# Graph attention layer: head 0 of four head groups transposed by VectorE in 32x32 blocks, with the blocks carried by DMA through DRAM

**Trace summary.** The page is one execution under the profiler, slowest core; times in us unless marked ns, Lnnn a source line. Parts: engine busy times, 40 slices in busy tenths (PEclk is TensorE's granted clock), DMA queues, the critical chain, the costliest instruction groups (busy, mean ns, idle before and its releaser), DMA issues.

```text
span 163.6 us, 3454 instructions; the slowest of 8 cores (161.9 to 163.6 us)
## 1 busy us (share of the span) xinstructions
PE 155.5 (95%) x1023; PEld 114.2 (70%) x1023; DVE 129.2 (79%) x331; ACT 120.0 (73%) x291; POOL 51.5 (31%) x92
## 2 busy tenths in 40 slices
PE   7899999997999999999999999999999999999960
PEld 2377789885656878567885779984499945867760
DVE  0447489798557999848988889989799997998793
ACT  3457479989969998877986868966779867995200
POOL 2004203103899582000330002940000783641112
PEclk9999999999999999999999999999999999999999
DMA  4797999993299002568549800002950012010022
GB/s 138 218 285 192 256 245 166 273 238 81 54 274 240 14 4 64 128 182 179 160 101 227 193 0 0 4 2 64 201 119 4 0 50 96 4 50 0 4 96 96
DMA packets 10674, 19.23 MB, mean 118 GB/s; under 512 B 1696, under 2 KB 4768, under 8 KB 10656
## 3 DMA queue, kind: packets, MB, share of 16 engines
q1 hardware_dynamic: 10656, 19.01, 46.6%
HBM read 8.00 MB, written 1.57 MB: 58 GB/s over the span
## 4 chain that ended last, share of the span: by engine, by line
PE 85%; ACT 4%; DMA 4%; DVE 2%; issue 2%; SPq 1%; POOLq 0%; POOL 0%; ACTq 0%; DVEq 0%
PE turn_bank L599 27%; PE chunk_bank L491 21%; PE o_bank L619 14%; PE score_bank L588 13%; DMA x_cols<-x_t 4%; PE score_bank L491 3%; PE chunk_bank L570 2%; PE score_bank L582 2%; PE o_bank L491 1%; ACT p_rows L717 1%; PE chunk_bank L545 1%; PE chunk_bank L522 1%; DVE kq_parts L832 1%; PE turn_bank L522 1%; ACT kq_parts L731 1%
## 5 line engine op out<-in xcount | busy, mean ns | idle before, releaser
L717 ACT ACTIVATE p_rows<-p_rows,neg_max 128x512 f32<-128x512 f32 x96 | 68.6, 717 | 8.5 <-DVE neg_max L810 8.0
L810 DVE CUSTOM_DVE_ANT_0 p_rows<-score_bank,adj_rows 128x512 f32<-128x512 f32 x96 | 63.5, 681 | 0.5 <-PE score_bank L588 0.5
L599 PEld LDWEIGHTS turn_bank<-ident,p_rows 128*128 128x128 f32 x384 | 45.7, 140 | 22.5 <-ACT p_rows L717 8.7
L599 PE MATMUL turn_bank<-ident,p_rows 128*128 128x128 f32 x384 | 59.0, 276 | 0.3 <-ACT p_rows L717 0.3
L765 ACT ACTIVATE pt<-turn_bank 128x512 f32<-128x512 f32 x50 | 29.6, 592 | 16.4 <-PE turn_bank L599 15.9
L588 PE MATMUL score_bank<-kq_stack 96*128 96x512 f32 x92 | 40.3, 438 | 0.6 <-DMA kq_stack<-kq_parts 0.6
L949 DVE COPY pt<-turn_bank 128x512 f32<-128x512 f32 x46 | 31.7, 689 | 10.3 <-PE turn_bank L599 9.6
L619 PE MATMUL o_bank<-pt,v_rows 128*32 128x512 f32 (+1 forms) x224 | 24.6, 540 | 0.0
L588 PEld LDWEIGHTS score_bank<-kq_stack 96*128 96x128 f32 x92 | 17.4, 189 | 2.1 <-issue 1.3
L717 ACT ACTIVATION_READ_ACCUMULATOR p_rows<-p_rows,neg_max 128x1 f32 x96 | 18.2, 190 | 0.0
L434 POOL TENSOR_TENSOR ot_lo<-o_cols,ot_hi 128x512 fp32r<-128x512 f32 x3 | 3.9, 1290 | 31.1 <-ACT ot_hi L756 31.1
(11 more groups left out here) (111 smaller groups left out, 208.6 us busy)
## 6 DMA issues: line engine op xcount, KB each, us to landing
kq_stack<-kq_parts SPq DMA_DIRECT2D x72, 128.0 KB, 3.8
adj_rows<-adj SPq DMA_DIRECT2D x8, 256.0 KB, 6.3
x_cols<-x_t SPq DMA_DIRECT2D x6, 256.0 KB, 8.3
resid<-x SPq DMA_DIRECT2D x2, 768.0 KB, 6.6
out<-resid SPq DMA_DIRECT2D x8, 192.0 KB, 1.9
pt<-w SPq DMA_DIRECT2D x6, 192.0 KB, 6.3
pt<-w SPq DMA_DIRECT2D x1, 576.0 KB, 8.4
resid<-w SPq DMA_DIRECT2D x1, 576.0 KB, 5.4
```

The lines of the kernel that those rows point to most:

```text
L599: last = pe.transpose(turn_bank[u % TURN_BANKS][:, m * P:(m + 1) * P], p_rows[:, u % SLOTS, m * P:(m + 1) * P], ident[:, :])
L717: nc.scalar.activation(p_rows[:, u % SLOTS, :], p_rows[:, u % SLOTS, :], ACT.Exp, bias=neg_max[:, u:u + 1], scale=-1.0, accum_out=row_sum[ ...
L810: nc.vector.tensor_tensor_reduce(p_rows[:, u % SLOTS, :], score_bank[u % SCORE_BANKS][:, :], adj_rows[:, t, :], -1.0, BIG, ALU.add, ALU.mi ...
```

**Old kernel.**

| what | value |
|---|---|
| time, median of 3 runs | 166.48 us (165.71 to 166.92) |
| profiled execution, its own time | 165.49 us |
| its span, slowest core | 163.6 us (161.9 to 163.6 over the cores) |
| granted clock of TensorE by core | 0.990 to 0.999 of full speed |
| busy: PE, DVE, ACT, POOL | 155.5, 129.2, 120.0, 51.5 us |
| first and last start of a unit's transposes on PE | 19.0 and 151.5 us, for 96 units |
| chain that ended last: PE's share | 85% |
| DMA: packets, bytes, mean rate | 10674, 19.23 MB, 118 GB/s |

**Computes.**

```python
q = (x @ Wq.T).reshape(B, N, 12, 32)          # N = 512, hidden 384
k = (x @ Wk.T).reshape(B, N, 12, 32)
v = (x @ Wv.T + bv).reshape(B, N, 12, 32)
a = jnp.einsum('bnhd,bmhd->bhnm', q, k) * SCALE + adj[:, None, :, :]
pad_mask = jnp.all(a == 0, axis=-1)
a = jnp.where(pad_mask[..., None], -jnp.inf, a)
a = jnp.nan_to_num(jax.nn.softmax(a, axis=-1))
o = jnp.einsum('bhnm,bmhd->bnhd', a, v).reshape(B, N, 384)
out = layernorm(x + o @ Wo.T + bo)
```

**Modification.** For head 0 of groups 1 to 4 (16 of the 96 units), VectorE transposes `p_rows` in 32x32 blocks into a staging tile (`resid[:, 1]`, later `x_cols`). For each pair of such units (one half of a group), four transfers write the blocks to a scratch tensor in DRAM, one for each 32 partitions, and one reads it back to `pt` so that each key has a partition of its own. TensorE has no transposes for these units, and ScalarE and VectorE have no evictions. The weighted sum of head 0 reads `pt` in runs of 32 elements and waits for the transfers. SyncE's transfers of `kq_stack`, `resid` and the second adjacency are put in the order of steps beside the new ones. `VECTOR_UNITS`, `PV_AT` and the chunks stay as they are; 11 of the 16 units are in `VECTOR_UNITS`.

```diff
+BY_DMA_GROUPS = range(1, 5)
+BY_DMA_HEADS = (0,)
+BLOCK = 32
+STACK_AT = {17: (0, 2), 31: (1, 0), 47: (1, 1), 66: (1, 2)}
+RESID_AT = {22: 0, 55: 1}
+ADJ_AT = {40: 0, 48: 1}
...
+def by_dma(u):
+    return u // UNITS_G in BY_DMA_GROUPS and unit(u)[3] in BY_DMA_HEADS
...
+        block_rows = nc.dram_tensor("block_rows", [len(BY_DMA_GROUPS) * HALVES, P // BLOCK, BLOCK, PER_HALF, P // BLOCK, NT * BLOCK], F32).ap()
...
+            def blocks_to_dram(h):
+                sp.wait_ge(blocks_turned, PER_HALF * dma_halves(h))
+                for r in range(P // BLOCK):
+                    of = stage(h)[r * BLOCK:(r + 1) * BLOCK, :].rearrange("i (n c e) -> i n c e", n=PER_HALF, c=P // BLOCK)
+                    to = scratch(h)[:, :, :, r].rearrange("c i n e -> i n c e")
+                    sp.dma_start(to, of).then_inc(blocks_out, 16)
+
+            def blocks_back(h):
+                sp.wait_ge(blocks_out, 16 * (P // BLOCK) * dma_halves(h))
+                if h >= PT_SLOTS:
+                    sp.wait_ge(pv_done, (h - PT_SLOTS) // HALVES + 1)
+                to = pt[:, h % PT_SLOTS, BY_DMA_HEADS[0]].rearrange("p m n -> p (m n)")
+                sp.dma_start(to, scratch(h).rearrange("c i n r e -> (c i) (n r e)")).then_inc(blocks_landed, 16)
...
-            load_resid(0)
-            stack(0, 2)
-            stack(1, 0, lambda: load_adj_half(1, 0))
-            load_resid(1)
-            load_adj_half(1, 1)
-            stack(1, 1)
-            stack(1, 2)
+            for s in range(TOTAL):
+                h, r = divmod(s, UNITS_H)
+                if h // HALVES in BY_DMA_GROUPS and r == 1:
+                    blocks_to_dram(h)
+                for first, (b, g) in STACK_AT.items():
+                    if s in range(first, first + 2 * A, 2):
+                        stack(b, g, ((s - first) // 2,))
+                if h // HALVES in BY_DMA_GROUPS and r == 3:
+                    blocks_back(h)
+                if s in RESID_AT:
+                    load_resid(RESID_AT[s])
+                if s in ADJ_AT:
+                    load_adj_half(1, ADJ_AT[s])
...
+                    wait(pe, blocks_landed, 16 * dma_halves(last_unit // UNITS_H))
...
+                    if G * b + g in BY_DMA_GROUPS and a in BY_DMA_HEADS:
+                        keys = pt[:, slots[0]:slots[1] + 1:slots[1] - slots[0], a].rearrange("p s m n -> p s (m n)")
+                        keys = keys.rearrange("p s (k m j) -> p s k m j", m=NT, j=BLOCK)[:, :, :, m, :]
...
-                turn_p(s)
+                if not by_dma(s):
+                    turn_p(s)
...
-                if s not in VECTOR_UNITS:
+                if not by_vector(s) and not by_dma(s):
...
-                wait(dve, turned, u + 1 - SLOTS)
+                if u >= SLOTS and not by_dma(u - SLOTS):
+                    dve.wait_ge(turned, turns(u - SLOTS))
+                if u >= SLOTS and by_dma(u - SLOTS):
+                    dve.wait_ge(blocks_turned, dma_takes(u - SLOTS))
...
+            def turn_blocks(u):
+                h, n2 = u // UNITS_H, unit(u)[4]
+                dve.wait_ge(exp_done, u + 1)
+                wait(dve, blocks_out, 16 * (P // BLOCK) * (dma_halves(h) - 1))
+                if u >= 2 * UNITS_G:
+                    dve.wait_ge(x_lo_by_pool, G)
+                p = p_rows[:, u % SLOTS, :].rearrange("p (m c i) -> p c m i", m=NT, i=BLOCK)
+                to = stage(h)[:, n2 * N:(n2 + 1) * N].rearrange("p (c m j) -> p c m j", m=NT, j=BLOCK)
+                nc.vector.transpose(to, p).then_inc(blocks_turned, 1)
...
                 if s + AHEAD < TOTAL:
                     row_max(s + AHEAD)
+                if by_dma(s):
+                    turn_blocks(s)
...
-                if s in VECTOR_UNITS:
+                if by_vector(s):
```

More of the change, by code:

```diff
@@ L118, in unit, with by_vector, turns, dma_takes @@
     return b, g, half, a, n2, half * PER_HALF + n2
+def by_dma(u):
+    return u // UNITS_G in BY_DMA_GROUPS and unit(u)[3] in BY_DMA_HEADS
+def by_vector(u):
+    return not by_dma(u) and u in VECTOR_UNITS
+def turns(u):
+    return sum(not by_dma(v) for v in range(u + 1))
 def vector_takes(u):
-    return sum(v <= u for v in VECTOR_UNITS)
+    return sum(by_vector(v) for v in range(u + 1))
 def scalar_takes(u):
-    return u + 1 - vector_takes(u)
+    return turns(u) - vector_takes(u)
+def dma_takes(u):
+    return u + 1 - turns(u)
+def turn_before(u):
+    return max((v for v in range(u) if not by_dma(v) and turns(v) == turns(u) - TURN_BANKS), default=None)
 def pv_pieces(step):
@@ L234, in build @@
         scores_done, max_done, exp_done = sem("scores_done"), sem("max_done"), sem("exp_done")
+        blocks_turned = sem("blocks_turned")
+        blocks_out, blocks_landed = sem("blocks_out"), sem("blocks_landed")
         turned, pt_by_vector, pt_by_scalar = sem("turned"), sem("pt_by_vector"), sem("pt_by_scalar")
@@ L259, in sum_cols, with stage, blocks, dma_halves @@
             return slice(halves[0] * HN, (halves[-1] + 1) * HN)
+        def stage(h):
+            tile = resid[:, 1].rearrange("p t d -> p (t d)") if h < 2 * HALVES else x_cols[:, :, :].rearrange("p t n -> p (t n)")
+            return tile[:, 0:PER_HALF * N]
+        def blocks(slots, a):
+            return pt[:, slots, a].rearrange("p m n -> p (m n)").rearrange("p (k m j) -> p k m j", m=NT, j=BLOCK)
+        def dma_halves(h):
+            return sum(x // HALVES in BY_DMA_GROUPS for x in range(h + 1))
         def heads(ap):
@@ L303, in load_resid, with scratch, stack @@
                     sp.wait_ge(w_lo_by_pool, len(W_PIECES) - W_BY_VECTOR)
+                else:
+                    sp.wait_ge(blocks_out, 16 * (P // BLOCK) * dma_halves(2 * HALVES - 1))
                 sp.dma_start(resid[:, b], x[b].rearrange("(t p) d -> p t d", p=P)).then_inc(resid_loaded, 16)
-            def stack(b, g, between=None):
+            def scratch(h):
+                return block_rows[dma_halves(h) - 1]
+            def blocks_to_dram(h):
[10 more added lines that the diff above has]
+                sp.dma_start(to, scratch(h).rearrange("c i n r e -> (c i) (n r e)")).then_inc(blocks_landed, 16)
+            def stack(b, g, order=range(A)):
                 n = G * b + g
@@ L312, in stack @@
                 sp.wait_ge(kq_lo_ready, 2 * n + 2)
-                order = (2, 3, 0, 1) if (b, g) == (0, 0) else range(A)
                 for a in order:
@@ L319, in stack @@
                                      kq_parts[own, n % KQ_SLOTS, parts].bitcast(F32)).then_inc(stack_loaded[g][a], 16)
-                    if between and a == order[1]:
-                        between()
             def store(b, t):
@@ L347, in load_rest @@
                     load_x(1, t)
-            stack(0, 0)
+            stack(0, 0, (2, 3, 0, 1))
             load_rest()
             stack(0, 1)
-            load_resid(0)
-            stack(0, 2)
-            stack(1, 0, lambda: load_adj_half(1, 0))
-            load_resid(1)
-            load_adj_half(1, 1)
-            stack(1, 1)
-            stack(1, 2)
+            for s in range(TOTAL):
[11 more added lines that the diff above has]
+                    load_adj_half(1, ADJ_AT[s])
             for b in range(B):
@@ L591, in turn_p @@
                 pe.wait_ge(exp_done, u + 1)
-                if u >= TURN_BANKS:
-                    if u - TURN_BANKS in VECTOR_UNITS:
-                        pe.wait_ge(pt_by_vector, vector_takes(u - TURN_BANKS))
+                before = turn_before(u)
+                if before is not None:
+                    if by_vector(before):
+                        pe.wait_ge(pt_by_vector, vector_takes(before))
                     else:
-                        pe.wait_ge(pt_by_scalar, scalar_takes(u - TURN_BANKS))
+                        pe.wait_ge(pt_by_scalar, scalar_takes(before))
                 for m in range(NT):
-                    last = pe.transpose(turn_bank[u % TURN_BANKS][:, m * P:(m + 1) * P], p_rows[:, u % SLOTS, m * P:(m + 1) * P], ident[:, :])
+                    last = pe.transpose(turn_bank[(turns(u) - 1) % TURN_BANKS][:, m * P:(m + 1) * P], p_rows[:, u % SLOTS, m * P:(m + 1) * P], ident[:, :])
                 last.then_inc(turned, 1)
@@ L617, in weigh_v @@
                     slots = sorted((h + k) % PT_SLOTS for k in range(len(halves)))
-                    keys = pt[:, slots[0], a, m, :] if len(halves) == 1 else pt[:, slots[0]:slots[1] + 1:slots[1] - slots[0], a, m, :]
+                    if G * b + g in BY_DMA_GROUPS and a in BY_DMA_HEADS:
+                        keys = pt[:, slots[0]:slots[1] + 1:slots[1] - slots[0], a].rearrange("p s m n -> p s (m n)")
+                        keys = keys.rearrange("p s (k m j) -> p s k m j", m=NT, j=BLOCK)[:, :, :, m, :]
+                    else:
+                        keys = pt[:, slots[0], a, m, :] if len(halves) == 1 else pt[:, slots[0]:slots[1] + 1:slots[1] - slots[0], a, m, :]
```

(8 more changed lines are left out.)

**After the run.** Run time went up by 4.8%.

The change makes the kernel slower: 174.75 us (median of 4, 173.07 to 183.15) against 166.09 us before on the same chip; the ratio is 1.0476, 95% interval 1.0403 to 1.0548.

The account below looks back on a forecast made before the run. TensorE was taken to bound the kernel where the change acts; 9.8 us off it would leave a gain of 5.5 us, less 1.5 charged for stalls, net 4, so 162.5 us, 157.5 to 168 in 8 of 10 cases.

Parts of the forecast that it names:

- TensorE bounds the kernel there: Between 41 and 129 us, roughly the four changed groups, TensorE is busy 87.9 of 88 us, VectorE 74.0.
- Sixteen units take 9.8 us off TensorE, all of it on the path: Changed groups: sixteen units' transposes leave TensorE, 0.61 us each by busy time, 9.8 us together, all on the path.
- two nearly full engines do not both stay full: In the window, TensorE at 78.1 us and VectorE at 77.4 give about 82.5 for 88, a gain of 5.5.
- A block transpose costs about as much as the copy, 0.69 us: VectorE's block transposes, priced at 0.69 us like the copy of the same size; VectorE gains 3.4 us of work.
- A round trip takes 10 to 13 us: Per pair of changed units: four 128 KB writes sharing the queues, then a dependent 512 KB read, 10 to 13 us.
- the first group has room: At the first changed group's weighted sum, the round trip was expected to fit without stalling TensorE.
- The room: From a group's last pair to its weighted sum: 8 to 11 units at 1.4 us each, 11 to 15 us.
- the charge: 1.5 us for TensorE stalls of about a microsecond each at the next two groups, meeting adjacency and residual loads.
- The way to the other side: Round trips of about 16 us make TensorE wait some 3 us more at three weighted sums: 169 us; slower 0.19.

**Why the prediction was wrong.**

It forecast 162.5 us (157.5 to 168), a gain; the kernel took 174.75 us. The main cause is that the blocks came back from DRAM later than the engines, which work in order, needed them: with TensorE's wait for the read-back taken out, the transfers still running, the kernel took 168.53 us, and with VectorE's wait at unit 32 for the staged writes gone too, 165.56 us, a ratio to before of 0.9956 (0.9922 to 0.9989).

- *TensorE bounds the kernel there.* Right before the change, which is why a wait of TensorE costs in full.
- *Sixteen units take 9.8 us off TensorE, all of it on the path.* Over-sized. With the block transposes but no transfers the kernel took 164.16 us, 2.7 us less than before (166.82 us in that comparison; ratio 0.9839, 0.9772 to 0.9906). A unit's busy time of 0.61 us counts overlap with the neighbours; in the chain a set of four mostly takes 0.44 us, 7.0 us for sixteen. From about 44 us to the end of the transposes, before and then without transfers (length, PE, PEld, DVE, ACT, POOL busy, clock, DMA share, GB/s):

```profile
44.00:151.30 107.30, 107.22 (x752) 78.04 (x752) 93.11 (x242) 87.12 (x217) 39.18 (x66) 1.00 0.38 92
```

```profile
43.90:148.70 104.80, 102.92 (x692) 71.94 (x691) 94.43 (x246) 84.92 (x212) 38.98 (x66) 1.00 0.37 94
```

  TensorE's busy time fell by 4.3 us, its idle time rose by 1.8. Waits of the kernel without transfers show who paces it (total, times, longest); before, the first of them was 8.7 us, 16 times:

```profile
PEld turn_bank L673 <- ACT p_rows L796: 13.1, 26, 1.5
...
ACT p_rows L796 <- DVE neg_max L892: 11.2, 19, 1.4
```

  ScalarE waits for VectorE's maximum, TensorE for ScalarE's exponential. The forecast that two nearly full engines do not both stay full was right in kind; it left 5.5 us, and 2.7 were there. Between 4.3 and 7.0 us of busy time I have no measured account.
- *A block transpose costs about as much as the copy, 0.69 us.* Right: 0.708 us.
- *A round trip takes 10 to 13 us; between a group's last pair and its sum lie 8 to 11 units, 11 to 15 us; TensorE stalls about a microsecond at two sums, the first group has room; 1.5 us charged.* This is the step that failed, in two of its terms.
  - The first group had no room. Its last trip took 13.1 to 15.9 us over the cores, from the end of the pair's second transpose to the landing of the read. The writes landed up to 7.08 us after their issue, behind a 768 KB load that the order of transfers puts at unit 22, in this group, and the read could be issued only then. That the load is the reason was not tested.
  - The room was over-sized. The last trips of the other three groups took 7.6 to 10.9 us, no longer than forecast. But where the sum begins 8 units behind the pair, TensorE was ready 7.5 us after the pair's last transpose, on every core, and not 11; it waited 0.9 to 3.6 us there. Two of these eight units are changed ones themselves, without transposes on TensorE, and on the slowest core TensorE had begun the first of the other six before VectorE ended the pair's transpose (87.21 and 87.75 us).

  Taking TensorE's wait out was worth 5.4 us by the ratios to before (1.0476 and 1.0149), over three times the charge. Its direct idle time in the trace is 2.9 to 4.8 us by core. Engines that run dry behind TensorE, and the stretches at the lower clock on several cores, would account for more; their shares were not measured apart.
- *Left out altogether: VectorE waits, in order, until the pair before it has left the staging tile.* At unit 32, the first of the second changed group, this held VectorE 2.43 us on the slowest core, with every row maximum queued behind it. It was worth 3 us once TensorE's wait was gone (168.53 to 165.56 us), and nothing before that (175.00 us against 174.75), because both waits end on the same late writes.
- *The way to the other side: trips of 16 us, three waits of 3 us more, 169 us.* The wait was this one, and on the slowest core the first group's trip did take 15.9 us; the later waits came from the short room and not from such trips. Its price was 5.75 us short, without VectorE's wait and the lower clock in it.

The lower clock could not be priced alone. In the profile of the change the three cores with a clock of 0.990 or more took 164.7 to 166.6 us, the five others 168.0 to 173.6 us; before, all took 161.9 to 163.6 us. But matmuls on zeros ahead of TensorE's wait gave 174.28 us, no gain, and even a core with 0.998 of the clock took 167.4 us with them.

The Trainium skill, "DMA: Bandwidth & Descriptors", section "Anatomy of one DMA", puts the fixed part of a transfer at about 2.0 us, mostly the confirmation that the last byte has landed, heaviest when the target is HBM; the figure is for transfers issued by another engine. The 2.6 us of 128 KB writes here are near it, and the trip, whose read is issued only after the writes have landed, pays such a part twice.

**What to carry to other kernels.**

A detour of data through DRAM is priced by its latest trip, not its median one: follow, in the queue that issues it, what stands ahead of the write, and hold the sum of issue, landing, second issue and second landing against the time until the consumer's turn in its engine's order. That time is to be counted in the work that is left after the change, from where the consumer stands when the producer ends: 8 units were 7.5 us here, not 11, as two of them had lost their transposes. Look for the second wait of such a detour, the reuse of its staging buffer, on the engine that produces; two waits that end on one late transfer hide each other, so that each is tried with the other one gone. The saving on the bounding engine is read from the chain, 0.44 us a set here, rather than from busy time, 0.61 us, and what its feeders then allow may be less still.

**What the runs showed of the hardware.**

TensorE's clock fell after short idle stretches on some cores: on the slowest core it was idle 2.24 us between 66 and 72 us and for some 2 us right behind, and from 72 to 79 us the granted clock was 0.54. Core 7, which waited at most 1.3 us at a time for the read-back, kept 0.996 over the run; but core 0 waited 2.2 us at once and kept 0.990, so that these runs give no length from which the clock falls. In the slowest core's profile there was such a stretch before the change acts as well (0.76 from 8 to 15 us), so that a part of its 173.6 us is not the change's: its first transposes began at 22.4 us, those of the others at 18.1 to 19.6. The next slowest core, 171.0 us, has no such stretch.
